# Attention and feed-forward stages run one after the other, with two buffers in the attention stage

### Which function is being tuned?

```python
# attention over the 16 heads of one token (not over tokens), 8 experts that are all summed
def attn(x, W_qkv, b_qkv, W_out, b_out):
    qkv = (einsum('bsd,de->bse', x, W_qkv) + b_qkv).reshape(B, S, 16, 3 * 64)
    q, k, v = qkv[..., :64], qkv[..., 64:128], qkv[..., 128:]
    a = softmax(einsum('bshd,bsgd->bshg', q, k) / 8.0, axis=-1)
    c = einsum('bshg,bsgd->bshd', a, v).reshape(B, S, 1024)
    return einsum('bsd,de->bse', c, W_out) + b_out

def ffn(x, Wg, Wu, Wd):            # Wg, Wu: 8 x 1024 x 4096, Wd: 8 x 4096 x 1024
    return sum((silu(x @ Wg[e]) * (x @ Wu[e])) @ Wd[e] for e in range(8))

x = x + layernorm(attn(layernorm(x)))
x = x + layernorm(ffn(layernorm(x)))
```

### What does the change do?

The feed-forward work inside the attention stage is taken out, with its buffers, its store and its reading back; all 256 passes run in the feed-forward stage. The memory goes to second buffers for the attention stage: `ln1`, `ln1T`, `prod`, `ctxt`, `ctxT`, `ln2tok`, `scr`, and the PSUM tiles `ps_tr` and `ps_mm`, whose waits go back two uses and not one. `x` is loaded and spilled in blocks of four tiles (2 MB) in two buffers, and not by the tile in four. S1 of the next tile is issued ahead of S3.

```diff
-    xf = Sa("xf", [128, 4, D], F32)
+    xf = Sa("xf", [128, 2, 4, D], F32)
-    ln1T = Sa("ln1T", [128, 8, 128], BF16)
+    ln1T = Sa("ln1T", [128, 2, 8, 128], BF16)
-    prod = Sa("prod", [128, 4096], BF16)
+    prod = Sa("prod", [128, 2, 4096], BF16)
-    ps_tr = Pa("ps_tr", [128, 8, 128], BF16)
-    ps_mm = Pa("ps_mm", [128, 512], F32)
+    ps_tr = Pa("ps_tr", [128, 2, 8, 128], BF16)
+    ps_mm = Pa("ps_mm", [128, 2, 512], F32)
-    acc_j0 = Sa("acc_j0", [128, 8, 512], F32)
-    wg_o = Sa("wg_o", [128, 2, 8, 256], BF16)
-    wu_o = Sa("wu_o", [128, 2, 8, 256], BF16)
-    wd_o = Sa("wd_o", [128, 2, 2, D], BF16)
...
     def S3(t_i):
         for n in range(6):
-            if n_qg[0] - 1 in tok_qkv_evac:
-                QE.wt('t', tok_qkv_evac[n_qg[0] - 1])
+            b = n % 2
+            if n_qg[0] - 2 in tok_qkv_evac:
+                QE.wt('t', tok_qkv_evac[n_qg[0] - 2])
...
     def S6(t_i):
         op('v', lambda v, p2=p2, psa=psa: v.tensor_scalar(
-            scr[:], psa(), stats[:, p2, 4:5], stats[:, p2, 5:6], ALU.mult, ALU.add), LNA)
+            tmpl[:], psa(), stats[:, p2, 4:5], stats[:, p2, 5:6], ALU.mult, ALU.add), LNA)
...
-    OV_GPS = 24 if (mode != 'A' and nt_lim == NT) else 0
-    def ov_gp(gp):
...
     S1(0)
     for t_i in range(nt_lim):
         if t_i >= 1:
             S6(t_i - 1)
             S7(t_i - 1)
         S2(t_i)
-        S3(t_i)
         if t_i + 1 < nt_lim:
             S1(t_i + 1)
+        S3(t_i)
         S4(t_i)
-        if t_i >= 4:
-            for _ in range(2):
-                if ov_next[0] < OV_GPS:
-                    ov_gp(ov_next[0])
-                    ov_next[0] += 1
         S5(t_i)
     S6(nt_lim - 1)
     S7(nt_lim - 1)
-    if OV_GPS > 0:
-        OA.wt('y')
-        op('y', lambda e: e.dma_start(accsp_d, acc_j0[:]), ASP, 16)
...
-    qs = [q for q in range(NQ) if not (q % 4 == 0 and q // 4 < OV_GPS)]
-    for i_, q in enumerate(qs):
-        emit_P1(q, i_)
-        if i_ >= 1:
-            emit_P2(qs[i_ - 1], i_ - 1)
-    emit_P2(qs[-1], len(qs) - 1)
+    for q in range(NQ):
+        emit_P1(q)
+        if q >= 1:
+            emit_P2(q - 1)
+    emit_P2(NQ - 1)
```

More of the change, by code:

```diff
@@ L82, in op @@
         return None
-    XL4 = [Ch("XL0"), Ch("XL1"), Ch("XL2"), Ch("XL3")]
+    XLa = Ch("XLa"); XLb = Ch("XLb")
     STa = Ch("STa"); STb = Ch("STb")
@@ L108, in build @@
     Pa = lambda n, sh, dt: actx.enter_context(nc.psum_tensor(n, sh, dt))
-    xf = Sa("xf", [128, 4, D], F32)
+    xf = Sa("xf", [128, 2, 4, D], F32)
     wqkv_sb = Sa("wqkv_sb", [128, 8, H3], BF16)
     wout_sb = Sa("wout_sb", [128, 8, D], BF16)
-    ln1 = Sa("ln1", [128, D], BF16)
-    ln1T = Sa("ln1T", [128, 8, 128], BF16)
+    ln1 = Sa("ln1", [128, 2, D], BF16)
+    ln1T = Sa("ln1T", [128, 2, 8, 128], BF16)
     qkv = Sa("qkv", [128, 2, H3], BF16)
-    prod = Sa("prod", [128, 4096], BF16)
[L116 to L119, removed]
+    prod = Sa("prod", [128, 2, 4096], BF16)
+    ctxt = Sa("ctxt", [128, 2, D], BF16)
+    ctxT = Sa("ctxT", [128, 2, 8, 128], BF16)
+    ln2tok = Sa("ln2tok", [128, 2, D], BF16)
+    scr = Sa("scr", [128, 2, D], F32)
     vtc = Sa("vtc", [128, 1024], BF16)
-    ps_tr = Pa("ps_tr", [128, 8, 128], BF16)
-    ps_mm = Pa("ps_mm", [128, 512], F32)
+    tmpl = Sa("tmpl", [128, D], F32)
+    ps_tr = Pa("ps_tr", [128, 2, 8, 128], BF16)
+    ps_mm = Pa("ps_mm", [128, 2, 512], F32)
     ps_att = Pa("ps_att", [128, 2, 2, 512], F32)
-    acc_j0 = Sa("acc_j0", [128, 8, 512], F32)
-    wg_o = Sa("wg_o", [128, 2, 8, 256], BF16)
-    wu_o = Sa("wu_o", [128, 2, 8, 256], BF16)
-    wd_o = Sa("wd_o", [128, 2, 2, D], BF16)
[L128 to L131, removed]
     x_r = x_d.rearrange("p (j i) d -> p j i d", i=4)
     xsp_r = xsp_d.rearrange("p (j i) d -> p j i d", i=4)
-    for t0 in range(4):
-        op('y', lambda e, t0=t0: e.dma_start(xf[:, t0], x_d[:, t0]), XL4[t0], 16)
+    op('y', lambda e: e.dma_start(xf[:, 0], x_r[:, 0]), XLa, 16)
+    op('y', lambda e: e.dma_start(xf[:, 1], x_r[:, 1]), XLb, 16)
     op('g', lambda g: g.dma_start(wqkv_sb[:], wqkv_d.rearrange("(k p) e -> p k e", p=128)), WIq, 16)
@@ L173, in ln_stats_psum @@
         VV.wt('s')
-        op('s', lambda s: s.activation(scr[:], src_fn(), AF.Square), SS)
+        op('s', lambda s: s.activation(scr[:, par], src_fn(), AF.Square), SS)
         SS.wt('v')
-        op('v', lambda v: v.reduce_sum(st_[:, 1:2], scr[:], axis=AX.X))
+        op('v', lambda v: v.reduce_sum(st_[:, 1:2], scr[:, par], axis=AX.X))
         op('v', lambda v: v.tensor_scalar_mul(st_[:, 0:1], st_[:, 0:1], 1.0 / D), VV)
@@ L209, in transpose_batch @@
         c = n_trb[0]; n_trb[0] += 1
-        if c - 1 in tok_tr_evac:
-            QE.wt('t', tok_tr_evac[c - 1])
+        s_ = c % 2
+        if c - 2 in tok_tr_evac:
+            QE.wt('t', tok_tr_evac[c - 2])
         tr_tok = None
         for k in range(8):
-            tr_tok = op('t', lambda t, k=k: t.transpose(ps_tr[:, k], src_fn(k), ident[:]),
+            tr_tok = op('t', lambda t, k=k, s_=s_: t.transpose(ps_tr[:, s_, k], src_fn(k), ident[:]),
                         TB if k == 7 else None)
         TB.wt('s', tr_tok)
-        ev = op('s', lambda s, dst=dst: s.activation(dst, ps_tr[:], AF.Copy), QE)
+        ev = op('s', lambda s, s_=s_, dst=dst: s.activation(dst, ps_tr[:, s_], AF.Copy), QE)
         tok_tr_evac[c] = ev
@@ L224, in S1 @@
     def S1(t_i):
+        j, i = divmod(t_i, 4)
+        jp = j % 2
         p2 = t_i % 2
-        xt = xf[:, t_i % 4]
+        xt = xf[:, jp, i]
         if t_i == 0:
             GI.wt('v'); VV.wt('v')
-        XL4[t_i % 4].wt('v', 16 * (t_i // 4 + 1))
+        if i == 0:
+            XJ = XLa if j % 2 == 0 else XLb
+            XJ.wt('v', 16 * (j // 2 + 1))
         ln_stats(lambda xt=xt: xt, p2)
         VV.wt('v')
-        if t_i >= 1:
-            TB.wt('v', tok_ln1_tr[t_i - 1])
+        if t_i >= 2:
+            TB.wt('v', tok_ln1_tr[t_i - 2])
         tok_ln1_w[t_i] = op('v', lambda v, xt=xt, p2=p2: v.tensor_scalar(
-            ln1[:], xt, stats[:, p2, 4:5], stats[:, p2, 5:6], ALU.mult, ALU.add), VE)
+            ln1[:, p2], xt, stats[:, p2, 4:5], stats[:, p2, 5:6], ALU.mult, ALU.add), VE)
     def S2(t_i):
+        p2 = t_i % 2
         VE.wt('t', tok_ln1_w[t_i])
@@ L240, in S2 @@
             GI.wt('t')
-        if t_i >= 1:
-            MM.wt('s', tok_qkv_mm[t_i - 1])
-        trt, ev1 = transpose_batch(lambda k: ln1[:, k * 128:(k + 1) * 128], ln1T[:])
+        if t_i >= 2:
+            MM.wt('v', tok_qkv_mm[t_i - 2])
+        trt, ev1 = transpose_batch(lambda k, p2=p2: ln1[:, p2, k * 128:(k + 1) * 128], ln1T[:, p2])
         tok_ln1_tr[t_i] = trt
@@ L254, in S3 @@
         for n in range(6):
-            if n_qg[0] - 1 in tok_qkv_evac:
-                QE.wt('t', tok_qkv_evac[n_qg[0] - 1])
-            op('t', lambda t, n=n: t.matmul(ps_mm[:], ones1[:],
-                                            bq_sb[:, n * 512:(n + 1) * 512], start=True, stop=False))
+            b = n % 2
+            if n_qg[0] - 2 in tok_qkv_evac:
+                QE.wt('t', tok_qkv_evac[n_qg[0] - 2])
+            op('t', lambda t, n=n, b=b: t.matmul(ps_mm[:, b], ones1[:],
+                                                 bq_sb[:, n * 512:(n + 1) * 512], start=True, stop=False))
             mt = None
             for k in range(8):
-                mt = op('t', lambda t, n=n, k=k: t.matmul(
-                    ps_mm[:], ln1T[:, k], wqkv_sb[:, k, n * 512:(n + 1) * 512],
+                mt = op('t', lambda t, n=n, b=b, k=k, p2=p2: t.matmul(
+                    ps_mm[:, b], ln1T[:, p2, k], wqkv_sb[:, k, n * 512:(n + 1) * 512],
                     start=False, stop=(k == 7)), MM if k == 7 else None)
@@ L265, in S3 @@
             tok_qkv_evac[n_qg[0]] = op(
-                's', lambda s, n=n, p2=p2: s.activation(
-                    qkv[:, p2, n * 512:(n + 1) * 512], ps_mm[:], AF.Copy), QE)
+                's', lambda s, n=n, b=b, p2=p2: s.activation(
+                    qkv[:, p2, n * 512:(n + 1) * 512], ps_mm[:, b], AF.Copy), QE)
             n_qg[0] += 1
@@ L281, in S4 @@
             gg = n_hg[0]; n_hg[0] += 1
-            if gg - 1 in tok_prod:
-                VV.wt('v', tok_prod[gg - 1])
+            sl = gg % 2
+            if gg - 2 in tok_prod:
+                VV.wt('v', tok_prod[gg - 2])
             qap = bass.AP(qh, qb + 192 * h0, [[2 * H3, 128], [192, 4], [0, 16], [1, 64]])
             kap = bass.AP(qh, qb + 64, [[2 * H3, 128], [0, 4], [192, 16], [1, 64]])
-            op('v', lambda v, qap=qap, kap=kap: v.tensor_tensor(
-                prod[:].rearrange("p (h g d) -> p h g d", h=4, g=16), qap, kap, ALU.mult), VV)
+            op('v', lambda v, sl=sl, qap=qap, kap=kap: v.tensor_tensor(
+                prod[:, sl].rearrange("p (h g d) -> p h g d", h=4, g=16), qap, kap, ALU.mult), VV)
             VV.wt('v')
             for half in (32, 16, 8):
[L290 to L293, removed]
+                op('v', lambda v, sl=sl, half=half: v.tensor_add(
```

(172 more changed lines are left out.)

24 lines of the change are left out of this document (5 added, 19 removed).

### What did one profiled run look like?

How to read it: one execution, slowest core, us unless ns; L and a number is a source line. 1 busy time by engine, 2 the same in 40 slices (tenths; PEclk the granted TensorE clock), 3 DMA queues, 4 the chain that set the end, 5 groups by cost and what they waited for, 6 DMA issues and landing times.

```text
span 7422.9 us, 72347 instructions; the slowest of 8 cores (7414.7 to 7422.9 us)
## 1 busy us (share of the span) xinstructions
PE 5791.9 (78%) x26240; PEld 2538.9 (34%) x26240; DVE 3333.9 (45%) x4628; ACT 826.9 (11%) x1371; POOL 284.4 (4%) x346
## 2 busy tenths in 40 slices
PE   2224444433444699999999999999999999999993
PEld 0001111111111344444444444444444444444441
DVE  4665555555554334434443333333334443443447
ACT  0001111110101111111111111111111111111111
POOL 0000000000000000000000000000000000000000
PEclk7567777777778899999999999999999999999996
DMA  4003332222232433333333222322222222322222
GB/s 79 11 6 48 51 54 46 40 40 40 41 50 37 77 52 52 52 52 52 52 52 50 36 35 35 47 39 35 35 43 44 35 35 40 46 35 35 37 33 91
DMA packets 290965, 327.62 MB, mean 44 GB/s; under 512 B 6336, under 2 KB 235712, under 8 KB 289984
## 3 DMA queue, kind: packets, MB, share of 16 engines
q0 software_dynamic: 281952, 285.24, 26.4%
q1 hardware_dynamic: 8672, 37.75, 1.4%
HBM read 589.32 MB, written 18.87 MB: 82 GB/s over the span
## 4 chain that ended last, share of the span: by engine, by line
PE 76%; DVE 16%; issue 3%; ACT 2%; DMA 1%; DVEq 0%; ACTq 0%; POOL 0%; SPq 0%; POOLq 0%
PE ps_g L602 22%; PE ps_u L607 22%; PE ps_d L634 22%; PE ps_mm L261 3%; PE og L446 2%; DVE prod L331 2%; PE ou L451 2%; DVE prod L290 2%; DVE prod L327 2%; DVE prod L286 2%; DVE acc_j L479 2%; PE og L471 2%; PE ps_att L363 1%; DVE hb_o L461 1%; ACT qkv L266 1%
## 5 line engine op out<-in xcount | busy, mean ns | idle before, releaser
L617 DVE TENSOR_TENSOR hbuf<-silb,ps_u 128x512 bf16<-128x512 bf16 x928 | 638.5, 688 | 2627.1 <-PE ps_u L607 2627.1
L602 PE MATMUL ps_g<-ln2T,wg_b 128*128 128x512 bf16 x7424 | 1755.4, 379 | 41.0 <-DMA wd_b<-wd 41.0
L607 PE MATMUL ps_u<-ln2T,wu_b 128*128 128x512 bf16 x7424 | 1754.2, 379 | 0.0
L634 PE MATMUL ps_d<-hbuf,wd_b 128*128 128x512 bf16 x7424 | 1640.0, 379 | 0.0
L648 DVE TENSOR_TENSOR acc<-ps_d,acc 128x512 f32<-128x512 f32 x1832 | 1266.2, 692 | 300.2 <-PE ps_d L634 275.4
L602 PEld LDWEIGHTS ps_g<-ln2T,wg_b 128*128 128x128 bf16 x7424 | 726.6, 98 | 918.0 <-issue 42.9
L607 PEld LDWEIGHTS ps_u<-ln2T,wu_b 128*128 128x128 bf16 x7424 | 726.7, 98 | 876.4 <-issue 1.1
L634 PEld LDWEIGHTS ps_d<-hbuf,wd_b 128*128 128x128 bf16 x7424 | 726.4, 98 | 875.9
L613 ACT ACTIVATE silb<-ps_g 128x512 bf16<-128x512 f32 x928 | 554.1, 597 | 4235.4 <-PE ps_g L602 4235.4
L446 PE MATMUL og<-ln2T,wg_o 128*128 128x512 bf16 x768 | 201.8, 410 | 695.8 <-DVE hb_o L461 652.1
L446 PEld LDWEIGHTS og<-ln2T,wg_o 128*128 128x128 bf16 x768 | 72.8, 102 | 817.4 <-issue 754.9
(11 more groups left out here) (99 smaller groups left out, 2011.0 us busy)
## 6 DMA issues: line engine op xcount, KB each, us to landing
wg_b<-wg POOLq DMA_DIRECT2D x64, 1024.0 KB, 12.1
wu_b<-wu POOLq DMA_DIRECT2D x64, 1024.0 KB, 17.0
wd_b<-wd POOLq DMA_DIRECT2D x64, 1024.0 KB, 21.1
wg_o<-wg POOLq DMA_DIRECT2D x48, 512.0 KB, 8.7
wu_o<-wu POOLq DMA_DIRECT2D x48, 512.0 KB, 10.8
wd_o<-wd POOLq DMA_DIRECT2D x48, 512.0 KB, 12.4
xf<-x SPq DMA_DIRECT2D x16, 512.0 KB, 3.9
xspill<-xf SPq DMA_DIRECT2D x16, 512.0 KB, 2.6
```

The lines of the kernel that those rows point to most:

```text
L602: gt = op('t', lambda t, par=par, kh=kh, kd=kd, bk=bk, toks=toks: t.matmul(ps_g[:, bk], wg_b[:, par, kd, kh * 128:(kh + 1) * 128], ln2T[:, ...
L607: ut = op('t', lambda t, par=par, kh=kh, kd=kd, bk=bk, toks=toks: t.matmul(ps_u[:, bk], wu_b[:, par, kd, kh * 128:(kh + 1) * 128], ln2T[:, ...
L617: mul_tok[c] = op('v', lambda v, kh=kh, bk=bk, c=c, idx=idx: v.tensor_tensor(hbuf[:, idx % 2, kh], silb[:, c % 2], ps_u[:, bk], ALU.mult), ...
L634: dt_ = op('t', lambda t, par=par, m=m, mi=mi, kh=kh, idx=idx: t.matmul(ps_d[:, mi], wd_b[:, par, kh, m * 128:(m + 1) * 128], hbuf[:, idx ...
```

### What were the times without the change?

| | us |
|---|---|
| median of 5 timed executions | 8463.29 |
| lowest and highest | 7934.74, 8550.52 |
| profiled execution, its own time | 7424.45 |
| its span (slowest core) | 7422.9 |
| TensorE busy | 5791.9 (78%) |
| VectorE busy | 3333.9 (45%) |
| ScalarE busy | 826.9 (11%) |

### What was predicted before the run?

Feed-forward was taken as bound by TensorE, attention by a chain through all engines; +498 and -822 us gave -324, 7099 us profiled. With timed executions at 1.14 times the profiled one, it took 8130 us, range 7700 to 8430.

### Did it help?

Change in run time: -5.1%.

| | before | after |
|---|---|---|
| median of the timed executions, us | 7987.26 (10) | 7279.2 (6) |
| lowest and highest | 7425.7, 8550.52 | 7041.52, 8191.55 |
| lowest timed, us | 7425.7 | 7041.52 |

The kernel is faster: the ratio is 0.9489, 95% interval 0.944 to 0.9539. The lowest times differ by 384 us.

A forecast was written before the change was run, and what follows sets the result against it.

The forecast's parts named there:

- The main cause: Attention stage: overlapping feed-forward passes saves less than it stretches the tiles, with TensorE only 44% busy.
- The price of the moved work: Feed-forward stretch: 24 passes of 96 matmuls return to it at 20.73 us each, +498 us.
- Attention and handover: Attention ends at 1615 us, handover loses about 8 of 41.5 us; feed-forward starts at 1649 instead of 2471 us, -822 us.
- the tile without overlap: Attention stage: a tile without passes falls from 104.1 to about 97.8 us.
- the evacuations: Attention tile: second buffers remove the wait for each evacuation, 12.9 us over three tiles, or 4.3 us a tile.
- The sum: Whole kernel: -324 us, giving 7099 us for the profiled execution, ratio 0.956.
- the norm's place in ScalarE's order: Attention tile: the next tile's first norm no longer waits behind the six evacuations; 2 us allowed, most being hidden.
- The step that failed: Whole kernel: timed executions took 1.14 times the profiled one; 8130 us taken, between gains of 217 and 370 us.
- the two ways that the prediction reckoned with: Additional timed time: all in the feed-forward stretch (passes +605 us, gain 217 us), or spread evenly (gain 370 us).
- The strongest way to a slower kernel: Feed-forward stretch: longer unbroken matmuls at 1.27 instead of 1.22 times take 6740 us, whole 8530 us; slower given 0.07.

### Why was the prediction right in its direction, and wrong in its time?

- **The main cause** was foreseen: the feed-forward work inside the attention stage cost more there than after it. With that work alone moved out the kernel took 7189 instead of 7428 us, 238 us of the gain; the second PSUM buffers (125 us when taken back) and the next tile's norm ahead of the projection (27 us when put back) account for the other 148, down to 7041 us. Each weight group had stretched the attention stage by 30.0 us and costs 20.73 us in the feed-forward stage. In the tile read it hid only 16 of 192 matmuls, because the multiplication that frees their PSUM banks stands behind the tile's whole attention in VectorE's order (TensorE idle for 51.36 us). With the same matmuls and loads, but no matmul waiting for VectorE or ScalarE (the silu and the use of the result left out), the overlapped tiles took 119.3 and not 164.0 us and the kernel 6915 us. The prediction had said that the overlap saves less than it stretches, from TensorE being busy for 44% of the stage and tiles that take longer, and had not named this order: it had the size from the trace, and not the reason.
- **The price of the moved work**, 24 passes of 20.73 us, +498 us, was right: measured 5307 - 4809 = 498 us.
- **Attention and handover.** Forecast: feed-forward starts at 1649 us. Measured: 1592 us, 57 us sooner. The mis-sized term is the tile without overlap: 97.8 us forecast, 93.85 measured, over 15 tiles 59 us. (The last tile took 5 us longer than allowed, and the start and the handover together 2 us less.) The prediction allowed 4.3 us a tile for the evacuations, the idle time before the bias matmuls alone, where going back to single PSUM buffers cost 8.1 us: beside the waits, the second group of the projection ran at TensorE's lower clock in 13 tiles of 16 (3.59 us for eight matmuls, and 1.90 at the upper), the two batches of transposes cost 1.4 us more, and 0.8 us lay between the output projection and the second norm. The sum left these out. The other term, 2 us for the norm's place in ScalarE's order, measured 1.64 us.
- **The sum**: -324 us forecast for the profiled execution (7099 us), -384 us measured between the lowest times (7426 and 7042); as a ratio 0.956, and measured 0.949. The direction held, with the size 60 us short for the reason above.
- **The step that failed** is the one from the profiled execution to the predicted time. The prediction held the 1.14 between the timed executions and the profiled one to be a property of the kernel and multiplied its sum up: 8130 us, range 7700 to 8430, where the median was 7279 us and the lowest time 7042. Five further executions of before ran from 7426 to 8040 us and brought its median from 8463 to 7987. Of the 14 executions of the kernel after on record, from 7042 to 8199 us, 7 lie inside the range and 7 below it: where a median of six falls among them is in part chance. In after's profiled execution the cores show where such time lies: one core has 7042.1, another 7381.7 us, both open the last tile's attention together (at 1478.9 and 1479.4 us), and from 5300 to 6899 us the slower one does 6385 matmuls at a granted clock of 0.85, the other 7409 at 1.00. The busy time by stretch of the slower core:

```profile
1592.00:3200.00 1608.00, 1608.00 (x7447) 728.78 (x7446) 638.62 (x926) 187.57 (x313) 47.89 (x57) 1.00 0.27 39
3200.00:5300.00 2100.00, 2100.00 (x9450) 938.73 (x9449) 814.50 (x1181) 235.25 (x394) 60.49 (x72) 0.97 0.25 37
5300.00:6899.00 1599.00, 1599.00 (x6385) 676.24 (x6384) 550.89 (x799) 158.83 (x266) 42.84 (x51) 0.85 0.23 34
```

  So this share differs from execution to execution, and a time multiplied by it had no firm ground. That the additional time lies in the feed-forward stretch, one of the two ways that the prediction reckoned with, was right about the place.
- **The strongest way to a slower kernel**, an unbroken stretch that runs at 1.27 times its profiled time, did not come about: after's lowest execution has all eight cores at a mean clock of 0.903 or 0.904, the value of the core above that had 5307 us of unbroken matmuls at 1.00, and its highest, 8191.55 us, lies below the 8550.52 of before.

### What carries over to other kernels?

Work that is to fill another engine's gaps has to be placed in the order of every engine that it needs, not only of the one with the gap: here one multiplication of 0.68 us behind 52 us of other work held back 176 of 192 matmuls, and the silu before it stood behind the attention's exponential on ScalarE. Before such an overlap is kept, compare what one unit of it adds to the stage that it is put in with what it costs by itself (30.0 against 20.73 us). And a span that is reckoned from an undisturbed profile should be compared with undisturbed executions, by a ratio, rather than scaled by whatever the median of a few executions was.

### What was not expected of the hardware?

Single PSUM buffers cost the projection more than their waits: 6.0 us a tile, with waits of 4.2. The second group of eight matmuls ran at the lower clock in 13 tiles of 16 (3.59 us), and with two buffers in none wholly so (1.90 us in 8 of them). The same single buffers with the same waits of 0.84 us in the kernel before left it at the upper clock in 10 of 11 tiles that follow an overlapped one, so that the waits alone don't decide it. Matmuls of 128x512 ran at a granted clock of 1.00 for 5.3 ms on end on all eight cores with the overlap alone taken out, and in the profiled execution of the kernel after at 0.85 from 5300 us on, on one of the cores read, while another core kept 1.00.
